# Output projections of two tiles moved into the attention stream, and every transpose given to TensorE

## The diff under test

In the first half of attention a group stays at three units; from group 86 on it has two, so that the third bank of each score buffer (psE) is free. The value projections of the pairs and the output projections of tiles 0 and 1 (eight quarters of eight matmuls, one matmul every second unit) run through these two banks during the second half. The residual and second norm of tile 0 are done there too. The transposes of Ob and of the second norm leave the DMA queue: TensorE turns them by matmuls with the identity, and VectorE (ScalarE for the later tiles' norms) copies them out of PSUM. In the per-tile stage the turns of the next tile's norm stand ahead of the last quarter of the feed.

```diff
-NG = -(-NU // W)
+G3 = 86
+NG = G3 + (NU - W * G3) // 2
-PAIR_AT = tuple(range(NH - 1, NH + 12)) + (2 * NH - 3, 2 * NH - 1)
+NHEAD = 2
+QUARTER_AT = (18, 19, 20, 21, 23, 25, 27, 29)
+PAIR_AT = (22, 22, 24, 26, 28, 30)
+E_USES = [("V", pi) for pi in range(8)]
+for _i in range(18, 2 * NH):
+    E_USES += [("O", k) for k, at in enumerate(QUARTER_AT) if at == _i]
+    E_USES += [("V", 8 + k) for k, at in enumerate(PAIR_AT) if at == _i]
+E_USES += [("N", j) for j in range(4)]
...
+        psE = [psS[i][:, 1024:1536] for i in range(2)]
...
 # sync
-            for pi in range(NH):
-                c, p = divmod(pi, NH // 2)
-                sp.wait_ge(v_ob, 2 * pi + 2)
-                sp.dma_start_transpose(
-                    out=woL[p][:, c * 512:(c + 1) * 512].rearrange("p (t r) -> p t r", r=128),
-                    in_=Ob[pi % NOB][:, :]).then_inc(d_ob[pi % NOB], 16)
...
-            flip2(0)
-            flip2(1)
...
 # tensor
+            def turn_pair(pi, ps):
+                te.wait_ge(v_ob, 2 * pi + 2)
+                for t in range(4):
+                    mm = te.matmul(ps[:, t * 128:(t + 1) * 128], Ob[pi % NOB][:, t * 128:(t + 1) * 128],
+                                   ident_b[:, :], start=True, stop=True)
+                mm.then_inc(t_U, 1)
+            def turn_norm(q, t0, n, ps):
+                for t in range(n):
+                    mm = te.matmul(ps[:, t * 128:(t + 1) * 128],
+                                   ln2b[q % 2][:, (t0 + t) * 128:(t0 + t + 1) * 128], ident_b[:, :],
+                                   start=True, stop=True)
+                return mm
+            def wait_e(n):
+                te.wait_ge(a_exp, G3)
+                if n >= 2:
+                    te.wait_ge(v_E, n - 1)
+            def quarter(k, p):
+                q, c = divmod(k, 4)
+                n = E_AT["O", k]
+                if p == 0:
+                    te.wait_ge(d_wo, 16)
+                    wait_e(n)
+                if k == 0:
+                    te.wait_ge(v_E, p + 1)
+                mm = te.matmul(psE[n % 2], woL[p][:, q * 128:(q + 1) * 128],
+                               wo_b[:, p * D + c * 512:p * D + (c + 1) * 512],
+                               start=(p == 0), stop=(p == 7), skip_group_check=True)
...
 # attend
-                    if kt == 11 and i in PAIR_AT:
-                        value_pair(PAIR_AT.index(i), psO[(i + 1) % 2][:, :], min(i + 3, 2 * NH))
+                    if kt == 11 and i >= 3 and i % 2 == 1:
+                        te.wait_ge(v_qx, min(i + 3, 2 * NH))
+                        te.wait_ge(v_ob, i)
+                        turn_pair((i - 3) // 2, psO[(i + 1) % 2])
+                    if i in (NH, NH + 1) and kt % 4 == 1 and (i, kt) != (NH + 1, 13):
+                        pi = 4 * (i - NH) + kt // 4
+                        wait_e(pi)
+                        value_pair(pi, psE[pi % 2])
...
+                    if i in QUARTER_AT and kt % 2 == 1:
+                        quarter(QUARTER_AT.index(i), kt // 2)
+                    for k, at in enumerate(PAIR_AT):
+                        if i == at and kt == (9 if k == 1 else 5):
+                            n = E_AT["V", 8 + k]
+                            wait_e(n)
+                            value_pair(8 + k, psE[n % 2])
+                    for j, at in enumerate(((30, 9), (30, 13), (31, 1), (31, 5))):
+                        if (i, kt) == at:
+                            n = E_AT["N", j]
+                            wait_e(n)
+                            te.wait_ge(v_ln2, 1)
+                            turn_norm(0, 4 * j, 4, psE[n % 2]).then_inc(t_E, 1)
...
 # tensor, per tile
-            project_out(0, psW)
-            te.wait_ge(v_ob, 2 * NH)
-            project_out(1, psF)
             te.wait_ge(d_agw, 16)
             gate(0)
...
                 feed_end(q, 0)
                 feed_end(q, 1)
+                if q == 0:
+                    turn_pair(NH - 1, psW[:, 1536:2048])
+                    value_pair(NH - 2, psW[:, 1024:1536])
                 feed(q, 2)
                 feed_end(q, 2)
+                if q + 1 < RT_O:
+                    te.wait_ge(v_ln2, q + 2)
+                    te.wait_ge(a_A, q + 1)
...
+                    for half in range(2):
+                        turn_norm(q + 1, 8 * half, 8, psW[:, half * 1024:(half + 1) * 1024]).then_inc(t_N, 1)
                 feed(q, 3)
                 feed_end(q, 3)
                 if q + 1 < RT_O:
                     gate(q + 1)
+                if q == 0:
+                    value_pair(NH - 1, psW[:, 1536:2048])
...
 # scalar
             for e in range(2, NG):
+                if e == group_of(23 * RT_F + 8):
+                    rs_wo(0)
+                if e == group_of(27 * RT_F + 12):
+                    rs_ln2(0)
                 exponential(e)
+            def norm_out(q):
+                for half in range(2):
+                    ac.wait_ge(t_N, 2 * q - 1 + half)
+                    if q >= 2:
+                        ac.wait_ge(t_F, 4 * (q - 1))
+                    ac.activation(lnT2[q % 2][:, half * 1024:(half + 1) * 1024],
+                                  psW[:, half * 1024:(half + 1) * 1024], AF.Identity).then_inc(a_N, 1)
...
 # vector
+            def quarter_out(k):
+                q, c = divmod(k, 4)
+                n = E_AT["O", k]
+                ve.wait_ge(t_E, n + 1)
+                m = vs.after(ve.bn_stats(st6b[q][:, c * 6:(c + 1) * 6], psE[n % 2]))
+                ve.tensor_copy(wo_s[q][:, c * 512:(c + 1) * 512], psE[n % 2]).then_inc(v_E, 1)
+                return m
...
 # vector, in head i
+                if i >= 3 and i % 2 == 1:
+                    turn_out((i - 3) // 2, psO[(i + 1) % 2][:, :])
+                if i - 1 in QUARTER_AT:
+                    k = QUARTER_AT.index(i - 1)
+                    n = quarter_out(k)
+                    if k % 4 == 3:
+                        wo_mean(k // 4, n)
...
+                if i == 24:
+                    wo_x(0, wo_s[0])
+                if i == 26:
+                    x_stats(0)
+                if i == 28:
+                    ln2(0)
...
 # vector, per tile
             gate_a(0)
-            value_out(NH - 1, psW[:, 1536:2048])
+            wo_x(1, wo_s[1])
+            gate_b(0)
+            x_stats(1)
             ln2(1)
```

More of the change, by code:

```diff
@@ L36 @@
 NG0 = 4
-PAIR_AT = tuple(range(NH - 1, NH + 12)) + (2 * NH - 3, 2 * NH - 1)
+NHEAD = 2
[6 more added lines that the diff above has]
+E_USES += [("N", j) for j in range(4)]
+N_E = len(E_USES)
+E_USES += [("V", NH - 2), ("V", NH - 1)]
+E_AT = {use: k for k, use in enumerate(E_USES)}
 GR = 4
@@ L51, with first_unit, group_of @@
 N_X = len(X_USES)
+def first_unit(e):
+    return W * e if e <= G3 else W * G3 + 2 * (e - G3)
+def group_of(u):
+    return u // W if u < W * G3 else G3 + (u - W * G3) // 2
 def _yarn_cos_sin(seq_len=SEQ, dim=64):
@@ L174, in build_full @@
         wv_b = kmem.take("wv_b", [128, NH * 64])
[L175 to L179, removed]
+        wo_s = [kmem.take(f"wo_s{i}", [128, D], F32) for i in range(NHEAD)]
+        xr = [kmem.take("xr0", [128, D], F32)]
+        ln2b = [kmem.take("ln2b0", [128, D])]
+        st6b = [kmem.take(f"st6b{i}", [128, 24], F32) for i in range(2)]
+        st6c = [kmem.take(f"st6c{i}", [128, 24], F32) for i in range(2)]
+        mvb = [kmem.take(f"mvb{i}", [128, 2], F32) for i in range(2)]
+        mvc = [kmem.take(f"mvc{i}", [128, 2], F32) for i in range(2)]
+        rstdb = [kmem.take(f"rstdb{i}", [128, 1], F32) for i in range(2)]
+        rstdc = [kmem.take(f"rstdc{i}", [128, 1], F32) for i in range(2)]
+        nbw = kmem.take("nbw", [128, RT_O], F32)
         amem = Stretch(nc, kmem.at, SB_HI)
+        Ob = [amem.take(f"Ob{i}", [128, 512]) for i in range(NOB)]
+        b1 = amem.at
+        cT = amem.take("cT", [128, SEQ])
+        cK = amem.take("cK", [128, RT_F * 65])
         QX = [amem.take(f"QX{i}", [128, 512]) for i in range(3)]
         eS = [amem.take(f"eS{i}", [128, W * 512]) for i in range(NE)]
-        Ob = [amem.take(f"Ob{i}", [128, 512]) for i in range(NOB)]
         rec = [amem.take(f"rec{i}", [128, 4], F32) for i in range(2)]
@@ L214, in build_full @@
         two = Stretch(nc, a0, qmem.at)
-        xr = [two.take(f"xr{i}", [128, D], F32) for i in range(2)]
+        xr.append(two.take("xr1", [128, D], F32))
+        lnT2 = [two.take(f"lnT2_{i}", [128, D]) for i in range(2)]
         three = Stretch(nc, b1, d0)
         xr += [three.take(f"xr{i}", [128, D], F32) for i in range(2, NX)]
[L218 to L221, removed]
+        ln2b.append(three.take("ln2b1", [128, D]))
         st6f = [three.take(f"st6f{i}", [128, 24], F32) for i in range(2)]
-        mvb = [three.take(f"mvb{i}", [128, 2], F32) for i in range(2)]
-        mvc = [three.take(f"mvc{i}", [128, 2], F32) for i in range(2)]
         mvf = [three.take(f"mvf{i}", [128, 2], F32) for i in range(2)]
-        rstdb = [three.take(f"rstdb{i}", [128, 1], F32) for i in range(2)]
```

(175 more changed lines are left out.)

30 lines of the change are left out of this document (7 added, 23 removed).

## The program it belongs to

```python
x = x + _layernorm(attn(_layernorm(x)))          # 16 heads, latent rank 64, softmax over 2048 keys, then @ wo
x = x + _layernorm(ffn(_layernorm(x)))           # D = 2048

# ffn
base = x @ W.T + b
logits = x @ gate_w.T + gate_b
topk_logits, topk_idx = top_k(logits, 2)
gates = softmax(topk_logits)
xA = einsum('nd,erd->ner', x, lora_A)
delta = einsum('ner,eor->neo', xA, lora_B)       # the two chosen, weighted by gates, are added to base
```

## Where the time went without the edit

| | before |
|---|---|
| time, median of 3 runs | 572.09 us (571.08 to 572.18) |
| the profiled execution | 572.3 us |
| its span, slowest core | 570.8 us |
| TensorE matmul busy | 470.2 us (82%) |
| TensorE weight load busy | 255.0 us (45%) |
| VectorE busy | 322.0 us (56%) |
| ScalarE busy | 325.6 us (57%) |
| mean granted TensorE clock by core | 0.964 to 0.971 |

### Profiler output for the unedited kernel

The page is one execution under the profiler, slowest core; times in us unless marked ns, Lnnn a source line. Parts: engine busy times, 40 slices in busy tenths (PEclk is TensorE's granted clock), DMA queues, the critical chain, the costliest instruction groups (busy, mean ns, idle before and its releaser), DMA issues.

```text
span 570.8 us, 10311 instructions; the slowest of 8 cores (568.3 to 570.8 us)
## 1 busy us (share of the span) xinstructions
PE 470.2 (82%) x4032; PEld 255.0 (45%) x4032; DVE 322.0 (56%) x584; ACT 325.6 (57%) x342; POOL 24.7 (4%) x45
## 2 busy tenths in 40 slices
PE   0238759889989989889889889499999999999792
PEld 0224444355555555555555555244444444444341
DVE  3859883554444444555555532854765857668513
ACT  1436697589999999999999994102021211202112
POOL 3130000080000000000000000000000000000000
PEclk9999788999999999999999999879999999999987
DMA  8999800089999940010010025620514312221212
GB/s 218 269 260 318 262 12 2 1 109 177 176 175 163 175 57 13 10 10 11 10 11 10 11 52 167 207 38 7 178 75 111 148 37 90 95 38 74 38 73 74
DMA packets 36144, 56.57 MB, mean 99 GB/s; under 512 B 27840, under 2 KB 27840, under 8 KB 32000
## 3 DMA queue, kind: packets, MB, share of 16 engines
q1 hardware_dynamic: 30688, 39.86, 24.2%
q0 software_dynamic: 5408, 16.06, 17.5%
HBM read 57.29 MB, written 8.39 MB: 115 GB/s over the span
## 4 chain that ended last, share of the span: by engine, by line
PE 48%; ACT 23%; DVE 15%; DMA 7%; issue 4%; DVEq 1%; SPq 0%; ACTq 0%
ACT eS L827 21%; PE psF L677 19%; PE psW L654 9%; DMA xtmp<-x_full 7%; PE psS L576 7%; DVE u_s L969 3%; DVE QX L968 2%; PE psA L452 2%; DVE st L907 2%; PE psB L460 2%; PE psO L567 2%; DVE QX L974 1%; DVE t_s L972 1%; PE psF L690 1%; PE psF L687 1%
## 5 line engine op out<-in xcount | busy, mean ns | idle before, releaser
L827 ACT ACTIVATE eS<-psS 128x1536 bf16<-128x1536 f32 x171 | 233.0, 1472 | 12.6 <-PE psS L576 10.8
L576 PE MATMUL psS<-QX,cT 128*128 128x512 bf16 x512 | 139.6, 381 | 11.7 <-ACT eS L827 9.7
L677 PE MATMUL psF<-Wt,lnT 128*128 128x512 bf16 x512 | 119.6, 390 | 3.8 <-DVE xr L1130 3.8
L609 PEld LDWEIGHTS psO<-cK,eS 128*128 128x128 bf16 x2048 | 91.0, 98 | 46.2 <-issue 0.6
L609 PE MATMUL psO<-cK,eS 128*128 128x65 bf16 x2048 | 98.5, 193 | 0.5 <-ACT eS L827 0.5
L677 PEld LDWEIGHTS psF<-Wt,lnT 128*128 128x128 bf16 x512 | 50.9, 100 | 66.6 <-issue 10.4
L576 PEld LDWEIGHTS psS<-QX,cT 128*128 128x128 bf16 x512 | 38.1, 97 | 47.0 <-ACT eS L827 21.2
L438 PE MATMUL psP<-ident_b,lnb 128*128 128x128 bf16 x256 | 23.1, 257 | 42.2 <-DVE lnb L922 33.2
L654 PE MATMUL psW<-wo_b,woL 128*128 128x512 bf16 x224 | 49.5, 379 | 3.5 <-ACT a_sb L859 3.5
L1113 DVE BATCH_NORM_STATS2 st6f<-psF 128x6 f32<-128x512 f32 x32 | 21.5, 693 | 50.5 <-PE psF L690 50.5
L907 DVE BATCH_NORM_STATS2 st<-xtmp 128x6 f32<-128x512 f32 x64 | 39.5, 679 | 18.0 <-DMA xtmp<-x_full 18.0
(11 more groups left out here) (121 smaller groups left out, 388.7 us busy)
## 6 DMA issues: line engine op xcount, KB each, us to landing
xtmp<-x_full SPq DMA_DIRECT2D x16, 1024.0 KB, 12.8
Wt<-wt POOLq DMA_DIRECT2D x16, 512.0 KB, 53.7
xr<-x_full SPq DMA_DIRECT2D x8, 1024.0 KB, 6.6
out<-xr SPq DMA_DIRECT2D x7, 1024.0 KB, 4.0
wo_b<-wo POOLq DMA_DIRECT2D x1, 4096.0 KB, 31.1
wqkva_b<-wqkva POOLq DMA_DIRECT2D x1, 1024.0 KB, 15.3
out<-xr SPq DMA_DIRECT2D x4, 256.0 KB, 2.8
agw_b<-agw POOLq DMA_DIRECT2D x1, 544.0 KB, 77.6
```

The costliest lines, as they stand in the source:

```text
L576: mm = te.matmul(psS[buf(e)][:, j * 512:(j + 1) * 512], cT[:, kt * 128:(kt + 1) * 128], QX[i % 3][:, :], start=True, stop=True)
L609: mm = te.matmul(psO[i % 2][:, t * 65:(t + 1) * 65], eS[e % NE][:, j * 512 + t * 128:j * 512 + (t + 1) * 128], cK[:, kt * 65:(kt + 1) * 65 ...
L677: te.matmul(psF[:, c * 512:(c + 1) * 512], lnT2[q % 2][:, t * 128:(t + 1) * 128], Wt_sb[t][:, c * 512:(c + 1) * 512], start=(t == 0), stop ...
L827: ac.activation(eS[e % NE][:, 0:n], psS[buf(e)][:, 0:n], AF.Exp, scale=SCALE).then_inc(a_exp, 1)._wait_ge(t_S, e + 1)
```

## Timing with the edit

Run time went up by 1.3%.

| | before | after |
|---|---|---|
| time, median | 572.13 us (4 runs) | 579.79 us (4 runs) |
| ratio | | 1.0131, 95% interval 1.0107 to 1.0156 |
| the profiled execution | 572.3 us | 579.81 us |
| its span, slowest core | 570.8 us | 578.3 us |
| mean granted TensorE clock by core | 0.964 to 0.971 | 0.968 to 0.972 |

The kernel became 1.3% slower, where 567 us was forecast. Runs in which the clock of one die was held down for long are left out of every ratio: one of the four here, two of the four with three placements moved, one of the five with two units alone, and one of the eight of the kernel before in those jobs.

What follows compares the result with a forecast made beforehand. ScalarE was taken to set attention's pace, with TensorE becoming the limit in eight heads. 572.1 us plus 10 in attention minus 15 behind it gave 567 us, range 559 to 575.

Steps and rivals of the forecast that it cites:

- 10 us lost in attention: Attention: 8 us from TensorE becoming the limit in eight heads, about 2 us from turns and eviction waits.
- 15 us gained behind it: After attention: 20.7 us saved up to the second tile's feed, less 5.8 us for the norm's turns on TensorE.
- The turns and a few waits for evictions of the two free banks add about 2 us.: Attention: TensorE's turns and a few waits for the two free banks to be emptied cost about 2 us.
- TensorE fills its 0.8 us and becomes the limit there: about 1 us more for each of the eight heads, 8 us.: Eight attention heads: 64 output projection matmuls, 1.7 us per head, exceed TensorE's 0.8 us idle time; 8 us more.
- Narrower exponentials cost "0 to 2 us": Second half of attention: two units take 0.89 to 0.91 us against 1.34 for three, costing 0 to 2 us.
- The first stretch behind attention "saves 20.7 us": First projection after attention to second tile's feed: 50.5 us becomes about 30 us, as the gate starts at once.
- The norm's turns on TensorE ... add 5.8 us over the six later tiles.: Tile stage: the norm's 16 turning matmuls cost 0.96 us like the gate's, 5.8 us over six later tiles.
- The rival that it named, a TensorE stream that stalls on evictions: Attention: in-order TensorE stalls on evictions, attention grows 18 us, total 575 us; no own chance, slower overall had 0.22.
- a slack nearer 0.3 us per head: Attention, condition of the 575 us case: TensorE's real idle time is nearer 0.3 us per head than 0.8.

## Looking back

### Why the prediction was wrong

The forecast was 567 us, as 10 us lost in attention and 15 us gained behind it. Measured in the profiles, attention lost 15.6 us (2.4 in the first half, 13.2 in the second) and the part behind it gained 8.5. Both terms missed to the bad side, so the sign turned.

**The main cause of the slowdown is the order of instructions: at a few places TensorE, which takes its instructions in order, waits for an operation that stands late in the queue of VectorE or ScalarE.** The same change with the same work, with three placements moved that made TensorE wait for VectorE and with one ScalarE copy put ahead of another operation, runs at 0.9948 of the kernel before (interval 0.9932 to 0.9965), where the change as made runs at 1.0131. That is some 10.5 us, more than the 7.5 us by which the change had lost.

- *"The turns and a few waits for evictions of the two free banks add about 2 us."* This is the first step that failed. The turns took 2.4 us already in the first half. The waits took far more: TensorE stood still 2.5 us in head 22 for a bank that VectorE had not emptied and 3.4 us in three waits for finished heads that VectorE divided late, and ScalarE, which sets the pace, ran out of scores behind them for 2.51, 1.44 and 1.93 us. After the first of these the granted clock fell as well (0.86 over that head). Moving one value projection from unit 9 to 15, and tile 0's residual add, statistics and normalization into the odd heads, where VectorE evicts no quarter and no value projection, took 5.9 us out of the second half with nothing left out.
- The Trainium skill, page "PSUM — Partial Sum Buffer", section "Engine vs sequencer instructions", says that VectorE's queue is strictly first in, first out and that matmuls start in program order. The trace after the change agrees: a query projection waited 1.29 us because a division of 0.42 us stood behind a residual add of 2.34 us.
- *"TensorE fills its 0.8 us and becomes the limit there: about 1 us more for each of the eight heads, 8 us."* The idle time was read rightly (0.85 us per head over the second half of attention), but the price was too dear. With 48 of the 64 moved matmuls left out, 10.3 us of TensorE, the second half became only 2.8 us shorter, and 1.15 of these lie in head 22, which has none of the matmuls and merely kept its full clock. In the four heads 18 to 21, each with a quarter of a projection and without long stalls, the change cost 1.15 us in all (32.13 us against 30.98). Most of the price lay in the waits.
- *Narrower exponentials cost "0 to 2 us".* Alone in the kernel before they cost 3.1 us of the second half of attention, and 2.4 us of the whole by the ratio of 1.0042. The pitch of 0.909 us for two units lies within the forecast (0.89 to 0.91); it explains some 2 us, an estimate, and the rest of the 3.1 us is open.
- *The first stretch behind attention "saves 20.7 us".* The forecast's own terms add up to 29.9 us and so to a saving of 20.6. It saved 17.2, counted from the last head's end. The idea was right: gate and feed begin at once, and the wait for the gate weights was 2.4 us, as forecast (2.5). The rest went where the forecast saw nothing: the first projection of this stage waited 2.5 us for the eviction of the last value projection and then ran slowed, 8.75 us in place of 7.07. That wait too is in part one of order: with ScalarE's copy of the gate's sums put first it was 1.75 us.
- *"The norm's turns on TensorE ... add 5.8 us over the six later tiles."* The turns were sized well (0.89 us a tile against 0.96), but a tile grew by 1.59 us. The change also moved ScalarE's copy of the gate's sums behind the deviation of the feed, so that TensorE's next projection waited for the feed's statistics. With the copy put first a tile took 25.09 us in place of 25.78, and the kernel 575.6 us in place of 579.8. The whole diff has this exchange in ScalarE's order; the forecast counted only the added work.

So the forecast priced work by durations and did not walk the orders. The rival that it named, a TensorE stream that stalls on evictions, is the one that came true in attention (18 us were named, 15.6 measured); its other condition, a slack nearer 0.3 us per head, did not (0.85).

Of the second half's 13.2 us, 5.9 went when the three placements were moved, and 3.1 is what the narrower exponentials cost alone. Some 4 us are left. At most 1.6 of them are the 48 matmuls of the projections. The turns of eight more pairs would be 2.7 us at the first half's price (2.4 us for seven), an estimate. Whether these 4 us mean that TensorE has become the limit stays open: with the placements moved its matmuls are busy for 119.30 of the 125.77 us, which is more than the 118.46 us that this half took before, so by this measure no order of this work would bring the half all the way back.

### What to carry to other kernels

When work is moved into the idle time of an in-order engine, its busy time can be the smaller price: 10.3 us of matmuls gave back at most 2.8 us here when they were left out. One long wait hurts more than many short ones: before, twenty waits of at most 0.6 us for VectorE (9.7 us in all) left ScalarE waiting for scores for 2.6 us; after the change four waits of up to 2.5 us (5.9 us in all) came with 10.2 us. Each moved piece brings a wait on another engine's queue, so write down what stands in that queue ahead of the releasing instruction, and how long it takes, before the place is chosen. Put large helper operations where the helper's queue is light, and let a copy that frees the critical engine stand ahead of one that waits for statistics.

### What was unexpected of the hardware

A stall can cost more than its length: after 2.5 us of standing still in head 22, TensorE's granted clock fell to 0.50, the lower level (1.2 GHz), and two scores took 1.04 us in place of 0.59, so that the head took 10.9 us. It does not always: with 48 of the moved matmuls left out, none of them in this head, the same wait of 2.48 us was followed by scores at the full clock (granted 1.00), and the head took 9.7 us. The same holds for the wait of 2.46 us behind attention: the projection after it took 8.75 us in the change as made and 7.07 us at a granted clock of 1.00 with the three placements moved; there the clock had fallen at an earlier wait, of 2.37 us, and a feed took 5.14 us in place of 3.45.

Turning a 128x128 block by a matmul with the identity took 56 ns in a row of 16 (0.89 us / 16) at a granted clock of 1.00, no more than a gate matmul of 136 columns (0.96 us / 16, 60 ns).
